# The causal mask of a transformer layer's logits, accumulated by TensorE instead of added by VectorE

### Which function is being tuned?

```python
# B, T, D = 4, 2048, 2048; 16 heads of 128; hidden size 8192
def attn(query, w_q, b_q, w_k, b_k, w_v, b_v, w_o, b_o):
    q = (query @ w_q + b_q).reshape(B_, T_, NUM_HEADS, HEAD_SIZE)
    ...                                            # k and v likewise
    logits = jnp.einsum('bthd,bThd->bhtT', q, k) * jax.lax.rsqrt(jnp.float32(HEAD_SIZE))
    mask = (i >= j).astype(logits.dtype)
    logits = logits - 10000000000.0 * (1.0 - mask)
    weights = jax.nn.softmax(logits, axis=-1)
    attn = jnp.einsum('bhtT,bThd->bthd', weights, v).reshape(B_, T_, NUM_HEADS * HEAD_SIZE)
    return attn @ w_o + b_o

def ffn(x, W1, W2, W3):
    hidden = jax.nn.silu(x @ W1.T) * (x @ W3.T)
    return fwht(hidden) @ W2.T                     # Walsh-Hadamard transform over 8192

x = x + attn(_layernorm(x), ...)
x = x + ffn(_layernorm(x), ...)
```

### What does the change do?

The mask becomes a bf16 tensor, and each slot's logits end with one more matmul: the identity times the mask, accumulated onto the last 256 columns in PSUM. VectorE's addition and its semaphore `v_mask` go.

```diff
-    mask_h = nc.dram_tensor("maskt", [128, 256], F32, kind="ExternalInput").ap()
+    mask_h = nc.dram_tensor("maskt", [128, 256], BF16, kind="ExternalInput").ap()
...
-        mask_sb = view(200 * KB, F32, 256)
+        mask_sb = view(200 * KB, BF16, 256)
...
                 for lo in range(0, key_cols(s), 512):
                     hi = min(lo + 512, key_cols(s))
-                    ins = e.matmul(psum[:, base + lo:base + hi],
-                                   qT_g[g % 2][:, hh * TQ + s * 128:hh * TQ + (s + 1) * 128],
-                                   kT_g[g % 2][:, hh * T + lo:hh * T + hi], start=True, stop=True)
-                ins.then_inc(p_qk, 1)
+                    e.matmul(psum[:, base + lo:base + hi],
+                             qT_g[g % 2][:, hh * TQ + s * 128:hh * TQ + (s + 1) * 128],
+                             kT_g[g % 2][:, hh * T + lo:hh * T + hi], start=True, stop=(hi < key_cols(s)))
+                e.matmul(psum[:, base + key_cols(s) - 256:base + key_cols(s)], identb[:, :], mask_sb[:, :],
+                         start=False, stop=True).then_inc(p_qk, 1)
...
-                last = psum[:, base + key_cols(s) - 256:base + key_cols(s)]
                 e.wait_ge(p_qk, U + 1)
-                e.tensor_tensor(out=last, in0=last, in1=mask_sb[:, :], op=ALU.add).then_inc(v_mask, 1)
-                e.wait_ge(v_mask, U + 1)
                 e.tensor_reduce(nmax[:, col], psum[:, base:base + key_cols(s)], axis=mybir.AxisListType.X,
                                 op=ALU.max, negate=True).then_inc(v_max, 1)
...
-        masks.append(m)
+        masks.append(m.astype(bf))
```

More of the change, by code:

```diff
@@ L265, in build_nc @@
                                                     sem("v_nb1"), sem("v_ap1"))
-        v_v, v_mask, v_max, v_rl, v_scale = sem("v_v"), sem("v_mask"), sem("v_max"), sem("v_rl"), sem("v_scale")
+        v_v, v_max, v_rl, v_scale = sem("v_v"), sem("v_max"), sem("v_rl"), sem("v_scale")
         v_attn = sem("v_attn")
```

### Where does the old version spend its time?

The page is one execution under the profiler, slowest core; times in us unless marked ns, Lnnn a source line. Parts: engine busy times, 40 slices in busy tenths (PEclk is TensorE's granted clock), DMA queues, the critical chain, the costliest instruction groups (busy, mean ns, idle before and its releaser), DMA issues.

```text
span 2355.7 us, 29470 instructions; the slowest of 8 cores (2342.5 to 2355.7 us)
## 1 busy us (share of the span) xinstructions
PE 2199.6 (93%) x11456; PEld 1104.4 (47%) x11456; DVE 902.4 (38%) x1562; ACT 441.4 (19%) x640; POOL 161.3 (7%) x260
## 2 busy tenths in 40 slices
PE   2999999999997259999999999999999999999999
PEld 2646556556555024444444444444444444444444
DVE  4635555555555344511214222721232184122221
ACT  3633333333332110311111111111111100000000
POOL 0000000000000060000000000000000111111110
PEclk9999999999999579999999999999999999999999
DMA  8456546545546544744444444444444385575761
GB/s 217 127 82 104 92 73 109 91 79 104 90 73 126 150 85 78 209 72 72 72 72 73 75 79 78 72 72 72 72 74 77 65 134 91 80 145 94 131 113 55
DMA packets 199160, 225.49 MB, mean 96 GB/s; under 512 B 157296, under 2 KB 157424, under 8 KB 184048
## 3 DMA queue, kind: packets, MB, share of 16 engines
q0 software_dynamic: 33792, 142.62, 35.5%
q1 hardware_dynamic: 165232, 80.98, 14.9%
HBM read 303.26 MB, written 16.78 MB: 136 GB/s over the span
## 4 chain that ended last, share of the span: by engine, by line
PE 85%; DMA 6%; DVE 4%; ACT 3%; issue 1%; SPq 0%; DVEq 0%; ACTq 0%; POOLq 0%
PE pfd L558 19%; PE pfd L560 19%; PE pfd L595 19%; PE pfd L417 7%; PE pfd L404 6%; PE pfd L529 5%; DMA arena<-arena 4%; PE pfd L407 4%; PE pfd L491 3%; PE pfd L475 2%; DVE arena L765 2%; ACT arena L665 2%; DMA arena<-x 1%; PE pfd L541 1%; DVE arena L718 1%
## 5 line engine op out<-in xcount | busy, mean ns | idle before, releaser
L558 PE MATMUL pfd<-arena 128*128 128x512 bf16 x2048 | 777.4, 380 | 5.3 <-ACT arena L675 4.9
L560 PE MATMUL pfd<-arena 128*128 128x512 bf16 x2048 | 777.4, 380 | 0.0
L595 PE MATMUL pfd<-arena 128*128 128x512 bf16 x2048 | 442.3, 379 | 3.1 <-DVE arena L856 3.1
L814 DVE TENSOR_TENSOR arena<-arena,pfd 128x512 bf16<-128x512 bf16 x128 | 88.1, 688 | 642.0 <-ACT arena L698 642.0
L558 PEld LDWEIGHTS pfd<-arena 128*128 128x128 bf16 x2048 | 200.6, 98 | 247.8 <-issue 7.0
L595 PEld LDWEIGHTS pfd<-arena 128*128 128x128 bf16 x2048 | 200.3, 98 | 244.9 <-issue 3.5
L560 PEld LDWEIGHTS pfd<-arena 128*128 128x128 bf16 x2048 | 200.6, 98 | 242.2 <-issue 1.3
L417 PE MATMUL pfd<-arena 128*128 128x256 bf16 x2048 | 235.5, 273 | 5.5 <-ACT arena L637 4.6
L404 PE MATMUL pfd<-arena 128*128 128x512 bf16 x1024 | 231.9, 382 | 3.2 <-DMA arena<-wk 3.2
L665 ACT ACTIVATE arena<-pfd,arena 128x256 bf16<-128x256 f32 (+7 forms) x128 | 156.4, 1222 | 395.2 <-DVE arena L765 345.4
L698 ACT ACTIVATE arena<-pfd 128x512 bf16<-128x512 f32 x128 | 76.5, 598 | 773.7 <-PE pfd L560 773.7
(11 more groups left out here) (57 smaller groups left out, 1042.0 us busy)
## 6 DMA issues: line engine op xcount, KB each, us to landing
arena<-w POOLq DMA_DIRECT2D x64, 1024.0 KB, 8.3
arena<-w POOLq DMA_DIRECT2D x128, 256.0 KB, 5.4
arena<-x SPq DMA_DIRECT2D x16, 1024.0 KB, 6.8
arena<-wv POOLq DMA_DIRECT2D x8, 1024.0 KB, 10.4
arena<-wk POOLq DMA_DIRECT2D x8, 1024.0 KB, 10.2
arena<-wq POOLq DMA_DIRECT2D x8, 1024.0 KB, 9.4
arena<-wo POOLq DMA_DIRECT2D x4, 2048.0 KB, 14.8
arena<-x POOLq DMA_DIRECT2D x4, 2048.0 KB, 18.8
```

The costliest lines, as they stand in the source:

```text
L558: e.matmul(pf(2 * (n % 2)), w[:, dc * 128:(dc + 1) * 128], rhs, start=(dc == 0), stop=(dc == NDC - 1))
L560: ins = e.matmul(pf(2 * (n % 2) + 1), w[:, D + dc * 128:D + (dc + 1) * 128], rhs, start=(dc == 0), stop=(dc == NDC - 1))
L595: ins = e.matmul(pf(4 * half + q), hid[place[blocks[i]]][:, half * 512 + q * 128:half * 512 + (q + 1) * 128], w2_at[c][2 + i // 2][:, (i % ...
```

### What were the times without the change?

| | before |
|---|---|
| time, median of 3 runs | 2356.8 us |
| profiled execution: its own time, and its span | 2357.3 us, 2355.7 us |
| TensorE busy | 2199.6 us (93%) |
| VectorE busy | 902.4 us (38%) |
| ScalarE busy | 441.4 us (19%) |
| chain that ended last, by engine | PE 85%, DMA 6%, DVE 4%, ACT 3% |
| mask additions (L763) | 128, median 432 ns, first at 136.1, last at 851.1 us |
| logits (L475) | 87.6 us busy in 320 matmuls |

### What was expected?

TensorE was taken to bound the 112 slots with fills, the logits-to-exponential chain the last 16. Adding 12.5 us and gaining 5.3 us made +7.2 us, from 2356.8 to about 2364 us, range 2352 to 2372 us.

### What happened to the run time?

The kernel now needs 0.53% less time.

| | before | after |
|---|---|---|
| time | 2355.8 to 2357.7 us | 2344.0 to 2346.3 us |
| profiled execution: its own time, and its span | 2357.3 us, 2355.7 us | 2346.3 us, 2344.8 us |
| spans of the eight cores | 2342.5 to 2355.7 us | 2332.6 to 2344.8 us |
| TensorE busy | 2199.6 us (93%) | 2210.1 us (94%) |
| VectorE busy | 902.4 us (38%) | 843.4 us (36%) |

The ratio is 0.9947, with a 95% interval of 0.9924 to 0.9970: about 12.5 us faster, where 7 us slower was forecast. Some executions of most of the kernels ran with one die at a lower clock; they are left out of the ratios and of the times given.

What follows compares the result with a forecast made beforehand.

Steps and rivals of the forecast that it cites:

- 16 times 0.21: Last 16 slots, without fills: the added 256-column matmul costs about 0.21 us a slot at that stage's lower speed.
- 16 times 0.54: Last 16 slots: the path loses the step from the addition's start to the reduction's start, 0.54 us a slot.
- The gain is 0.33 us a slot, and over 16 slots 5.3 us: Last 16 slots, without fills: 0.54 us less chain against about 0.21 us more matmul, 5.3 us gained.
- a transpose that starts earlier may shorten waits near the end of the attention: End of the attention: named among smaller errors on both sides of the sum, with no size given.
- The fills cover the whole chain of mask, maximum and exponential, so what VectorE saves there is slack: 112 slots with fills: TensorE, busy 76.22 of 77 us, is the limit; VectorE, busy 42.52, saves no time.
- 112 * 0.11 = 12.5 us, all of it on the path: 112 slots with fills: each gains a 256-column matmul of about 0.11 us on TensorE, adding 12.5 us.
- The output projection and the feed-forward part are untouched, and shift as a block: Everything after the attention: its own length does not change.
- The strongest way to a slowdown: Slots with fills: identity's load and short matmul not hidden, 0.43 us each, 48 us, time 2400 us; chance of slower 0.02.

### Why was the prediction wrong?

*The main cause.* The kernel became 12.5 us faster (ratio 0.9947), mainly because one DMA transpose now starts ahead of a large load instead of behind it. The attention runs in 128 slots, each one head's work on one block of 128 query rows; in the first 112, TensorE runs "fills" behind the slot's logits, which are pieces of later projections. In the last slot with fills, VectorE is 0.45 us sooner relative to TensorE's last fill; so the transpose of that slot's probabilities is issued 0.02 us before the 8 MB load of the residual rows instead of 0.43 us after it. It then lands in 14.5 to 19.5 us instead of 29.8 to 31.7, and TensorE's longest wait falls from 28.7 to 15.5 us (means). It is shown from both sides: the change made in that one slot of 128 took the kernel to about 2347 us, where the kernel before took 2359 us beside it, and the addition put back in that one slot, with the rest of the change kept, lifted the ratio from 0.9947 to 0.9981. With the load moved out of the way, that transpose landed in 4.4 us and the long wait was gone.

*Where the sum missed.* The forecast was +7.2 us: 12.5 us more in the slots with fills, and 5.3 us less in the 16 slots without. Measured, as means of the cores, were 1.4 us more and 13.7 us less, so both stages lie below the forecast, by 11.1 and 8.4 us. The two halves of the change, run apart, show which terms failed. The matmul alone cost 13 us, where its two terms make 15.9 us (12.5, and 16 times 0.21). Taking the addition away alone, with no matmul in its place, gained 25 us, where the forecast has 8.6 us for it (16 times 0.54). So what failed is the worth of VectorE's time, in two steps, one in each stage. The chance of 0.97 for a time within 2% came true; the range of 2352 to 2372 us did not hold.

*"The gain is 0.33 us a slot, and over 16 slots 5.3 us": the step that failed in the last stage.* The size per slot was right where the chain of logits, maximum and exponential sets the pace (6.46 us became 6.13). One reading behind it was off without harm: the four logit matmuls of 1.65 us hold 1792 columns and not 2048, which makes 0.24 us for 256 columns, but the new matmul put the maximum 0.21 us further from the first logits, as forecast. What failed is that the last stage wasn't only that chain. It held a wait of 28.7 us for a transfer, a quarter of the stage's 116.6 us, and the sum had no term for it. Of the stage's 13.7 us, about 10 are the order of the two transfers, and 3.5 the chain (the stage's length with only the last slot with fills slowed again). The chain's part is below 5.3 us in part because time that is gained ahead of a wait for a transpose only lengthens that wait: in that kernel the two slots that hold such waits grew by 0.5 and 1.5 us. The prediction did say that "a transpose that starts earlier may shorten waits near the end of the attention", but as a small error. The list of TensorE's waits in this stretch, with its single entry of 27.6 us, would have shown how much was at stake, and the timeline, with the two issues at 753.35 and 753.78 us, that the order was within reach of the 0.54 us by which the chain gets shorter. That it turned, by 0.02 us, could not be read from them.

*"The fills cover the whole chain of mask, maximum and exponential, so what VectorE saves there is slack": the step that failed in the stage with fills, in one slot of four.* After the fourth and the eighth block of each head (s = 3 and s = 7) the next logits wait for the exponential just finished, and there the chain was longer than the fills, by 0.2 to 0.3 us in most of these 28 slots. With the shorter chain these slots shrank by 5.0 us in sum although TensorE's work in them grew. With the addition taken away and no matmul added, the stage with fills fell by 9.3 us, so VectorE's time there wasn't slack. What misled was the busy share: 76.22 of 77 us looks like an engine without gaps. The Trainium skill, in "Perfetto Trace Analysis", section "Per-instruction lifecycle: what the profiler-reported window actually captures", says that TensorE's end times are estimated from the size of the instruction and a delay of SBUF. The traces here agree: 24 fills are drawn as 5.34 us whether the next logits start 5.45 us after the first of them or 5.18.

*"112 * 0.11 = 12.5 us, all of it on the path": right price, too many slots.* The matmul takes 0.11 us beside the fills, as worked out from the row of 24 matmuls. With the addition kept, 86 of the 112 slots grew by about that much, and the stage by 8.5 us. With the whole change some seventy did, 7.6 us in sum; less the 5.0 us of the slots above, the stage grew by only 1.4 us. A difference of that size can be the spread between two executions: with the change made in the last of these slots alone, the stage came out 1.3 us shorter.

*"The output projection and the feed-forward part are untouched, and shift as a block": right.* From the output projection to the end it is 1486.7 us in both. *The strongest way to a slowdown*, a weight load that isn't hidden at 0.43 us a slot, did not happen: the fills start 0.11 us behind the mask's matmul, and the matmul's half alone cost 13 us, not 48.

### What carries over to other kernels?

Before pricing a change by the bottleneck engine, list the waits of each stage: a single large wait for a DMA can hold more than all the small terms, and moving an engine by half a microsecond may settle which of two transfers goes first. Where a large load and a small transfer that is needed soon are released at the same moment by two engines, set their order on purpose, by a wait of the load, instead of leaving it to a race: here the load held back until the last transpose had landed gave 2347.6 us against 2359.1 us, in one execution each. And find an engine's slack from the starts of its instructions in the slots where it waits for a chain, not from its busy share.

### What did the runs show of the hardware?

A transfer of small packets beside a load of large ones was slowed to the length of the load, packet for packet. This is the view of the DMA queues from 762 to 778 us, before (packets, MB, share of 16 engines); q0 carries the load, q1 the transposes:

```profile
q0 software_dynamic: 1330, 5.25, 93.8%
q1 hardware_dynamic: 1330, 0.34, 10.3%
```

Each queue got 1330 packets (1234 and 1234 on core 0 in the same window). But those of the load are 5.25 MB / 1330 = 3.9 KB and those of the transpose 0.34 MB / 1330 = 256 B, so the transpose got 6% of the bytes. Slot 111's transpose, 128 x 2048 bf16 or 512 KB, is 2,048 packets of 256 B; the load has 2,112 packets in all. Started together they end together: the transpose, which landed in 4.4 us with the load moved away, landed 0.4 us after the last part of the load, on each core before the change. The Trainium skill, in "DMA: Bandwidth & Descriptors", section "Queues, rings and completion order", says that each DMA engine takes turns between the queues that have work, one packet at a time. There a packet is a group of some descriptors, and the trace doesn't tell whether its packets of 256 B and 3.9 KB are that unit. As far as equal counts go the trace agrees, with 1330 packets against 1330.

A lead of half a microsecond was worth far more than half a microsecond of packets. These are the same queues from 754 to 757 us, first before and then after:

```profile
q0 software_dynamic: 70, 0.29, 59.3%
```

```profile
q1 hardware_dynamic: 1333, 0.34, 76.3%
q0 software_dynamic: 14, 0.06, 23.5%
```

Issued 0.02 us ahead, the transpose moved 1333 of its 2,048 packets in these 3 us, before the load had more than 14 through. Issued 0.43 us behind, it moved none.

The packet records of all eight cores say the same, and it holds both ways: the transfer that is issued first moves alone for about 2 us. Before the change the load's first packet came 1.6 to 1.9 us after its issue and the transpose's 1.9 to 2.5 us behind that. After it the transpose's first packet came 1.2 us after its issue and the load's 1.6 to 2.2 us behind that. How much the transpose moves in this time goes with its landing: on four cores 1295 to 1416 of its packets were ahead of the load's first, and it landed in 14.5 to 16.9 us; on the other four it was 870 to 984, and 18.1 to 19.5 us.

Why the packets of the second transfer start so late (the transpose's issue itself lasts 13.54 us instead of 2.60 when it is second) was not tried, and stays open.
